# Moving the transposes of the attention results to other PSUM banks and other steps

**Trace summary.** The page is one execution under the profiler, slowest core; times in us unless marked ns, Lnnn a source line. Parts: engine busy times, 40 slices in busy tenths (PEclk is TensorE's granted clock), DMA queues, the critical chain, the costliest instruction groups (busy, mean ns, idle before and its releaser), DMA issues. The chain is left out here.

```text
span 2917.4 us, 64307 instructions
## 1 busy us (share of the span) xinstructions
PE 2411.7 (83%) x18180; PEld 1323.8 (45%) x18199; DVE 2223.2 (76%) x6591; ACT 2293.1 (79%) x4255; POOL 711.4 (24%) x565
## 2 busy tenths in 40 slices
PE   2777777777777724865779999999999999999997
PEld 1555555555555413642434444444444444444443
DVE  3677777777777667777558888888888888888887
ACT  1777777777777635333679999999999999999996
POOL 3334353344334400122411111111111111111114
PEclk7899999999999956988789999999999999999999
DMA  3000000000000010000011121121111211111113
GB/s 76 13 17 17 11 11 12 20 11 11 11 17 15 1 42 1 0 29 0 0 36 53 43 58 43 44 58 43 53 49 43 58 43 45 56 43 56 45 43 87
DMA packets 182540, 96.04 MB, mean 33 GB/s; under 512 B 22539, under 2 KB 179291, under 8 KB 182491
## 3 DMA queue, kind: packets, MB, share of 16 engines
q1 hardware_dynamic: 182491, 95.45, 11.7%
HBM read 78.10 MB, written 4.73 MB: 28 GB/s over the span
## 5 line engine op out<-in xcount | busy, mean ns | idle before, releaser
L1971 DVE TENSOR_TENSOR c_Hl<-c_HF,c_Hh 128x512 f16<-128x512 f32 x1028 | 679.6, 688 | 161.2 <-ACT c_Hh L1858 144.9
L1854 ACT ACTIVATE c_HF<-c_H,c_b 128x512 f32<-128x512 f32 x1028 | 710.6, 691 | 64.4 <-PE c_H L1793 44.4
L1858 ACT ACTIVATE c_Hh<-c_H,c_b 128x512 f16<-128x512 f32 x1028 | 706.1, 687 | 0.0
L1909 POOL TENSOR_TENSOR c_EX<-c_euler,c_D 128x16 f32<-128x16 f32 x65 | 188.6, 2902 | 1195.2 <-DVE c_D L1944 1195.2
L1791 PE MATMUL c_H<-c_Ch,SH 128*128 128x512 f16 x1028 | 390.7, 380 | 0.0
L1792 PE MATMUL c_H<-c_Cl,SH 128*128 128x512 f16 x1028 | 390.6, 380 | 0.0
L1793 PE MATMUL c_H<-c_Ch,SH 128*128 128x512 f16 x1028 | 390.5, 380 | 0.0
L1802 PE MATMUL c_Y<-c_Hh,SH 128*128 128x512 f16 x1024 | 388.1, 379 | 0.1
L1804 PE MATMUL c_Y<-c_Hl,SH 128*128 128x512 f16 x1024 | 388.1, 379 | 0.0
L1803 PE MATMUL c_Y<-c_Hh,SH 128*128 128x512 f16 x1024 | 388.1, 379 | 0.0
L709 DVE CUSTOM_DVE_ANT_0 a_T<-a_S,a_POS 128x128 f32<-128x128 f32 x1024 | 234.9, 285 | 70.0 <-PE a_S L451 63.1
(11 more groups left out here) (296 smaller groups left out, 4382.7 us busy)
## 6 DMA issues: line engine op xcount, KB each, us to landing
c_CWB<-c_rows SPq DMA_DIRECT2D x260, 256.0 KB, 4.1
a_QN<-a_QH SPq DMA_DIRECT2D x128, 32.0 KB, 1.8
a_KN<-a_KH SPq DMA_DIRECT2D x128, 32.0 KB, 1.8
out<-d_O SPq DMA_DIRECT2D x16, 256.0 KB, 2.3
a_QN<-a_QL SPq DMA_DIRECT2D x64, 32.0 KB, 1.9
a_KN<-a_KL SPq DMA_DIRECT2D x64, 32.0 KB, 1.8
CUR<-in_ctx SPq DMA_DIRECT2D x1, 1848.0 KB
c_rows<-c_CWR SPq DMA_DIRECT2D x65, 8.0 KB, 1.4
```

What stands on the lines that cost most here:

```text
L1854: act.activation(HF[:, k % 4, :], bH[k % 4][:, :], ACT.Gelu_apprx_tanh, bias=b1[:, g % EXPERTS, f:f + 1], scale=1.0 / WSCALE).then_inc(hf_ ...
L1858: act.activation(Hh[:, g % 2, f, :], bH[k % 4][:, :], ACT.Gelu_apprx_tanh, bias=b1[:, g % EXPERTS, f:f + 1], scale=1.0 / WSCALE).then_inc( ...
L1909: pool.tensor_tensor(EX[:, :, :].rearrange("p t e -> p (t e)"), euler[:, :], D[:, :, :].rearrange("p t e -> p (t e)"), ALU.pow).then_inc(e ...
L1971: dve.tensor_tensor(Hl[:, g % 2, f, :], HF[:, k % 4, :], Hh[:, g % 2, f, :], ALU.subtract)\
```

**Starting point.**

| | us |
|---|---|
| median of 3 runs (lowest, highest) | 2921.62 (2919.28, 2922.58) |
| profiled execution | 2919.2 |
| its span | 2917.4 |
| busy in the span: PE, ACT, DVE, POOL | 2411.7, 2293.1, 2223.2, 711.4 |
| output sum of a pass (L746), first and last of ten starts between 300 and 900 us | 325.7, 859.7 |
| window 515 to 521 us (early steps of a pass), busy of 6.00: PE, DVE, ACT | 5.51, 5.97, 5.68 |
| window 539 to 545 us (late steps), busy of 6.00: PE, DVE, ACT | 4.34, 3.87, 4.16 |
| window 545 to 551 us (first steps of the tail), busy of 6.00: PE, DVE, ACT | 3.44, 1.10, 4.30 |

**Task.**

```python
scores = jnp.einsum('bhqd,bhkd->bhqk', q, k) / scale
scores = scores + (c2p + p2c) / scale          # relative positions, gathered from 64 buckets
probs = jax.nn.softmax(scores, axis=-1)
ctx = jnp.einsum('bhqk,bhkd->bhqd', probs, v)
out = ctx @ Wo + bo + hidden_states            # then layer norm
```

**Patch.** The transposes of the results of sequences 0 and 1 are made in steps 14 and 15 in banks G0 and G1, which the bucket tiles have left by then, and those of sequences 2 and 3 in steps 18 and 20 in banks E0 and E1. Normalisation, second transpose and projection of all four follow in steps 15 to 22. Units alternate between E0 and E1 without a turn for results, and the first position chunk waits until the results in G0 and G1 are normalised. `OC` has two buffers. ScalarE copies bank O to `OC` ahead of the step's exponential instead of behind it.

```diff
+OUT_ROWS, OUT_NORM, OUT_COLS = (14, 15, 18, 20), (15, 16, 18, 20), (16, 17, 19, 21)
...
-        OC = sb("OC", [P, UPB, S])
+        OC = sb("OC", [P, 2, UPB, S])
...
-        oc_ps = Count(sem("oc_ps"), NB, credit=1)
+        oc_ps = Count(sem("oc_ps"), NB, credit=2)
...
             def position_chunk(i, nxt, c):
...
+                if c == 0 and nxt:
+                    pe.wait_ge(on_ok.sem, on_ok.at(i, 2))
...
             def exp_transposes(i, w):
                 pe.wait_ge(e_ok.sem, e_ok.at(i, w + 1))
-                bank_free(i, slot_of(w))
+                if w < 2:
+                    pe.wait_ge(on_ok.sem, on_ok.at(i, 0))
+                else:
+                    pe.wait_ge(et_ok.sem, et_ok.at(i, w - 1))
                 for h in range(HG):
-                    last = pe.transpose(bE[slot_of(w) % 2][:, h * S:(h + 1) * S], E[:, w % 3, h, :], ident[:, :])
+                    last = pe.transpose(bE[w % 2][:, h * S:(h + 1) * S], E[:, w % 3, h, :], ident[:, :])
                 last.then_inc(et_ps.sem, 1)
...
-            def out_rows(i, b):
-                slot = SLOTS.index(("out", b))
+            def out_rows(i, b, last):
                 pe.wait_ge(oc_ok.sem, oc_ok.at(i, b + 1))
-                bank_free(i, slot)
+                if b >= 2:
+                    pe.wait_ge(et_ok.sem, et_ok.at(i, UNITS - 3 + b))
+                elif not last:
+                    pe.wait_ge(ab_ok.sem, ab_ok.at(i, 2 * TILES - 1 + b))
                 for g in range(UPB):
-                    last = pe.transpose(bE[slot % 2][:, g * S:(g + 1) * S], OC[:, g, :], ident[:, :])
+                    last = pe.transpose((bG + bE)[b][:, g * S:(g + 1) * S], OC[:, b % 2, g, :], ident[:, :])
...
-                    if u >= 9 and (u - 9) % UPB == 0 and u < 9 + UNITS:
-                        out_rows(i, (u - 9) // UPB)
-                    if u >= 10 and (u - 10) % UPB == 0:
-                        out_transpose(i, (u - 10) // UPB, last)
-                    if u >= 11 and (u - 11) % UPB == 0:
-                        out_project(i, (u - 11) // UPB)
+                    if u in OUT_ROWS:
+                        out_rows(i, OUT_ROWS.index(u), last)
+                    if u - 1 in OUT_COLS:
+                        out_project(i, OUT_COLS.index(u - 1))
+                    if u in OUT_COLS:
+                        out_transpose(i, OUT_COLS.index(u), last)
...
             def unit_columns(i, b):
                 act.wait_ge(pv.sem, pv.at(i, UPB * (b + 1)))
-                act.wait_ge(oc_ps.sem, oc_ps.at(i, b))
-                act.activation(OC[:, :, :].rearrange("p g s -> p (g s)"), bO[:, :], ACT.Copy).then_inc(oc_ok.sem, 1)
+                act.wait_ge(oc_ps.sem, oc_ps.at(i, b - 1))
+                act.activation(OC[:, b % 2, :, :].rearrange("p g s -> p (g s)"), bO[:, :], ACT.Copy).then_inc(oc_ok.sem, 1)
...
+                    if u >= 7 and (u - 7) % UPB == 0 and u < 7 + UNITS:
+                        unit_columns(i, (u - 7) // UPB)
                     if u < UNITS:
                         exponentials(i, u)
-                    if u >= 7 and (u - 7) % UPB == 0 and u < 7 + UNITS:
-                        unit_columns(i, (u - 7) // UPB)
-                    if u >= 10 and (u - 10) % UPB == 0:
-                        out_columns(i, (u - 10) // UPB)
+                    if u in OUT_COLS:
+                        out_columns(i, OUT_COLS.index(u))
...
-                    if u >= 9 and (u - 9) % UPB == 0 and (u - 9) // UPB < NB:
-                        softmax_outputs(i, (u - 9) // UPB)
+                    for b in range(NB):
+                        if u == OUT_NORM[b]:
+                            softmax_outputs(i, b)
```

More of the change, by code:

```diff
@@ L62, in row_x @@
     return ((kind * NG + g) * 2 + j) * NB + b
[L65 to L80, removed]
 class Count:
@@ L600, in exp_columns @@
                 act.wait_ge(pv.sem, pv.at(i, w - 2))
-                act.activation(ET[:, w % 3, :, :], bE[slot_of(w) % 2][:, :], ACT.Copy).then_inc(et_ok.sem, 1)
+                act.activation(ET[:, w % 3, :, :], bE[w % 2][:, :], ACT.Copy).then_inc(et_ok.sem, 1)
             def exponentials(i, u):
@@ L716, in softmax_outputs @@
                 dve.wait_ge(oc_ps.sem, oc_ps.at(i, b + 1))
-                o = bE[SLOTS.index(("out", b)) % 2][:, :].rearrange("p (h e) -> p h e", h=NH)
+                o = (bG + bE)[b][:, :].rearrange("p (h e) -> p h e", h=NH)
                 dve.reciprocal(rs[:, b % 2, :], o[:, :, DH]).then_inc(rs_ok.sem, 1)
```

**Predicted.** The attention passes were taken as bound by the ring TensorE, ScalarE, VectorE, GpSimd, not one engine. Late steps 2.4 and tail 1.8 us made 4.2 a pass, 67 in 16: 2921.6 - 67 = 2855 us, 8 in 10 between 2828 and 2886.

**Outcome.** The edit saved 2.8% of the run time.

The kernel after the change takes 2839.96 us (median; 2838.59 to 2843.88), the kernel before 2921.85 us in the same comparison. The ratio is 0.972, with a 95% interval of 0.9707 to 0.9734: 82 us less. The profiled execution took 2838.59 us with a span of 2836.9 us; busy times hardly moved (PE 2414.7, ACT 2286.8, DVE 2232.0, POOL 711.7), so what went is waiting.

A forecast was written before the change was run, and what follows sets the result against it.

The forecast's parts named there:

- the late steps: From step 8 on: ScalarE's wait for the bucket tiles, 2.4 us a pass, should go nearly whole.
- the tail: End of each pass: of 3.8 us of VectorE idle time half comes out, 1.8 us, as ScalarE's copies then bind.
- the second wait: TensorE's transposes of exponentials wait for the copy of the unit just before, 4.2 us a pass; it disappears.
- The rival: GpSimd and VectorE hold late steps anyway; first position chunk starts tail 1.2 us later: 2941 us; chance of slower 0.05.

**Why the prediction came out right, with two terms mis-sized.**

Below, the late steps of a pass are those from the first position addition of step 7 to that of step 15, the tail runs from there to the pass's output sum, and the early steps are the rest.

**The main cause.** TensorE works in program order, and twice over it was made to wait for a ScalarE copy with other engines' work queued behind it: for the copy of bank O, and, because results took turns with units in two PSUM banks, for the copy of the unit just before instead of the one before that. Both waits were removed. In the new layout, putting back the second wait alone, for 2 of the 16 units of a pass and with no work moved, brought the kernel from 2839.96 to 2901.40 us (+61.4); putting back the order of the copy alone, to 2882.46 us (+42.5); both, to 2938.29 us (+98.3), which is 17.8 us more than the kernel before. So without the removal of the waits the moved work gains no time; the 82 us hang on the waits. In the old layout, the copy put ahead gained 21.3 us by itself, and the new banks and steps without it 38.0 us.

These prices hold more than waiting. TensorE's granted clock over the passes was 0.98 before and 0.97 after, but 0.94 with the second wait or both put back, and the second wait was longer when put back (2.37 and 2.25 us) than it had been (1.50 and 1.66 us). With both waits back one pass of 14 ran at full clock: 57.75 us, where the shortest pass before took 58.51 and the shortest after 53.87. By these single passes 3.9 of the 4.6 us gained in a pass are the waits and 0.8 the moved work, and the loss of 17.8 us goes with the lower clock. That split is a reading of the traces and not shown by a run.

**The total.** Forecast were 4.2 us a pass, 67 us in all, 2855 us with a range of 2828 to 2886. Measured were 4.7 us a pass and 2839.96 us. Direction, mechanism and place (late steps and tail) held. The total is nearer than its terms: the late steps gave 1.5 us a pass more than forecast, the tail 0.6 less, and the early steps, left out of the sum, took 0.4. That these partly cancel is luck.

**The second wait was counted too high.** The forecast took all of TensorE's wait for copied exponentials, three times and 4.2 us a pass, as the wait that the turn causes. Only two of the three are: 1.50 us for unit 8 and 1.66 for unit 12, together 3.2 us. The third, 1.05 us for unit 3 in step 5, is for the copy two units back, and the kernel after has it still (1.05 us). The 4.2 us did not enter the sum, so the total did not suffer.

**The late steps were sized too small.** They were taken from one row, ScalarE's wait for bucket tiles, 2.4 us a pass, as what TensorE's stalls pass on, and it was to go nearly whole. That wait went from 22.0 to 7.7 us over nine passes, 1.6 us less a pass. Over steps 8 to 14 the sum of the step medians fell by 2.0 us, from 21.70 to 19.70 (steps 8 and 12, 3.28 and 2.99 us, stood still or grew by 0.08). But in the step from 14 to 15 no bucket tile is left, and there the stall was passed on straight to VectorE, which waited for the scores of the last unit behind the held transposes. VectorE's timeline of the kernel before has it:

```profile
544.26 0.29 DVE L709 CUSTOM_DVE_ANT_0 a_T<-a_S,a_POS 128x128 f32<-128x128 f32 x1 [1.86 <-PE a_S L451]
```

That step fell from 2.79 to 1.16 us. The rest of the 3.9 us, about 0.25, comes from the mean: three of the 14 passes before had late steps of 25.4 to 26.8 us, at a granted clock of 0.87 to 0.93, where the others took 24.5; after, three took 21.6 and the others 20.9. The row "DVE a_T waits for PE a_S" was in the list of waits before (31.9 us over nine passes, 20.6 after) and was left out of the sum. The late steps gave 3.9 us where 2.4 were forecast.

**The tail was sized too large.** Half of 3.8 us of idle time was forecast to come out, 1.8 us (half is 1.9); it was 1.2. The idle time on VectorE fell by 2.3 us (2.89, 2.01 and 0.42 us became 1.55 and 1.48), of which the two extra normalisations took 1.1. What is left is TensorE's own order: the first position chunk starts at 562.02 us, 0.87 us after the second normalisation ended (560.86 + 0.29), behind the transposes of unit 14, the value products of unit 12 and one result's transpose. That ScalarE's copies would then bind was not borne out: where TensorE waits for an evacuation in the tail, it is VectorE's that comes last (5.2 and 4.7 us over nine passes after), never ScalarE's.

**The rival did not come.** The first chunk, now behind two normalisations in bank G, was to start the tail 1.2 us later. It starts 562.02 - 559.13 = 2.89 us after the first addition of step 15; before it was 547.39 - 544.26 = 3.13 us. And GpSimd and VectorE did not hold the late steps at their old pace; VectorE had 5.5 of 24.5 us to give and now has 2.3 of 20.8.

**The first pass** gave twice its share: 8.6 us up to the first output sum, where the forecast counted 4.2 a pass. The last, from the 15th to the 16th, gave 4.3 us. The late steps of the first pass fell from 25.15 to 18.86 us (104.17 to 129.32 before, 103.62 to 122.48 after).

**Given back.** The early steps grew by 0.4 us a pass: TensorE starts the next pass at the lower clock after 10 of 14 passes, before after 5 (see below). And step 10 hardly fell, 4.42 to 4.16 us, though the 1.5 us stall in it went: a collision of VectorE and GpSimd has come into it (below).

**What to carry to other kernels.**

An in-order engine's wait costs what is queued behind it, so follow each removed wait to all engines that it held, step by step; summing only the largest follow-on wait here missed more than a third of the late steps' gain. Before results are given a turn among rotating PSUM banks, count what each later user then waits for: two banks with an extra visitor turn "the copy two units back" into "the copy one unit back". Two waits of one ring should be removed together: one alone gave 21 and 38 us here, both 82, and the moved work with both waits left in lost 17.8 us. Before such numbers are called an interaction of the waits, compare the granted clock of the kernels and their passes at full clock; here much of the difference was found there.

**What the runs showed of the hardware beyond expectation.**

**A wait of TensorE can be paid twice.** In the kernel after with the second wait put back, TensorE was granted 1.00 until the wait of 2.37 us and 0.61 and 0.54 in the 4 us behind it, that is, its 1.2 GHz level for most of that time; then 1.00 (2.4 GHz) again. The Trainium skill, "TensorE: Matmul & The Clock Gate", Part 1, has these two levels in its table and says that activity releases the lower one; the four transposes of 0.60 us at one level and 1.06 at the other agree. The length of the wait alone does not decide it. In the kernel before, the waits of 1.5 and 1.7 us left the clock at 1.00 in most passes, but in 2 of 14 both came with the fall, and those late steps took 26.82 us instead of 24.50. The first such wait, and the two stretches of 2 us around it (stretch; us, busy of PE, PEld, DVE, ACT, POOL; then granted clock, DMA share, GB/s):

```profile
291.79 1.09 PE L459 MATMUL a_E<-a_ident,a_E 128*128 128x128 f32 x4 [1.49 <-ACT a_ET L601]
290.00:292.00 2.00, 0.51 (x4) 0.30 (x3) 1.77 (x6) 1.13 (x3) 0.50 (x1) 0.92 0.00 0
292.00:294.00 2.00, 2.00 (x14) 1.01 (x14) 1.70 (x10) 0.00 (x0) 0.12 (x1) 0.50 0.00 0
```

The same fall comes at the seam between passes, oftener in the kernel after; there, by stretches of 2 us:

```profile
515.90:517.90 2.00, 1.68 (x58) 1.17 (x50) 1.93 (x4) 1.84 (x5) 1.17 (x3) 1.00 0.00 0
517.90:519.90 2.00, 0.81 (x32) 0.58 (x32) 2.00 (x5) 1.79 (x4) 0.00 (x0) 0.98 0.00 0
519.90:521.90 2.00, 1.77 (x8) 1.58 (x9) 0.59 (x2) 0.00 (x0) 0.00 (x0) 0.50 0.00 0
521.90:523.90 2.00, 1.93 (x9) 1.43 (x8) 0.99 (x9) 1.43 (x3) 0.00 (x0) 0.67 0.00 0
```

In 10 of the 14 passes the first addition came 2.08 or 2.09 us after the output sum instead of 1.45, and step 7 was reached 0.4 us later still. Before, it came late (1.89 to 2.09 us) in 5 of 14.

**VectorE and GpSimd collided.** The four instructions of the second layer norm, in step 9, took 1.15 or 1.16 us in each of nine passes before, and 1.89 us in each of nine passes after. Timelines of the kernel after, GpSimd and VectorE:

```profile
544.70 1.04 POOL L352 TENSOR_TENSOR a_T<-a_T,a_nm 128x512 f32<-128x512 f32 x1 [1.00 <-DVE a_nm L692]
```

```profile
544.44 1.89 DVE L749 TENSOR_SCALAR X<-a_R,a_mv,a_rstd 128x128 f32 x4
546.55 1.29 DVE L676 TENSOR_TENSOR a_AB<-a_G,a_HM 128x512 f16<-128x512 f32 x2 [0.22 <-DVE X L749]
```

One of the four takes up to 1124 ns where the median is 336 (longest before: 386), just as GpSimd subtracts for 1.04 us. Before, GpSimd's subtraction of that step (526.92 to 527.96 us) had mostly passed when the norm began at 527.65. The bucket tiles of TensorE then wait 1.32 us for VectorE. The six kernels differ in how long the subtraction lies beside the norm: not at all with the copy alone moved ahead in the old layout (norm 1.11 to 1.12 us), 0.3 us in the kernel before (1.15), all of its 1.04 us in the kernel after and in its three variants (1.89 to 1.90). The last norm of the kernel after, with no subtraction near, took 1.11 us. The Trainium skill, "GPSIMD Engine Reference", Specifications, says that GpSimd shares its SBUF interfaces with VectorE, with contention for VectorE instructions in a two-port mode or with two SBUF inputs; the norm's lengths in these traces agree. The 0.74 us are thus shown for the norm itself; what they cost a pass is not, as no run changed this overlap and nothing else.
